# Two side columns spread over the partitions by matmuls and ScalarE copies in place of a GpSimd broadcast

## The edit

The GpSimd broadcast of `sides_sb` into `ut` is taken out. In its place TensorE multiplies a row of ones (1 x 128) with four pieces of 512 columns of `sides_sb` into three PSUM banks, ahead of everything else that it does, and ScalarE copies each piece from PSUM to `ut`, ahead of its first check of the ring. The fourth piece reuses the bank of the first. The transfer of `sides` becomes the first on ScalarE's queue, where it was the sixth. VectorE sets the row of ones before `xr_sb`, and ScalarE waits for both before it issues the remainder's transfers.

```diff
--- before.py
+++ after.py
@@ -78,6 +78,8 @@
 WO_AT = W2_AT + L3
 WR_AT = WO_AT + 1
 SMALL = WR_AT + L1
+
+SPREADS = 2 * ROWS // GC
 
 FIRST_CUTS = (0, 4, 8, 16, 24, 32, 40)
 FIRST = list(zip(FIRST_CUTS, FIRST_CUTS[1:]))
@@ -150,6 +152,7 @@
         biases_landed = sem("biases_landed")
         blocks_cleared = sem("blocks_cleared")
         blocks_set = sem("blocks_set")
+        sides_spread = sem("sides_spread")
         ut_spread = sem("ut_spread")
         mix_step = sem("mix_step")
         l0_ready = sem("l0_ready")
@@ -229,18 +232,19 @@
                 nc.gpsimd.tensor_copy(w2_sb[rows, L3 * q:L3 * q + L3],
                                       small_sb[rows, W2_AT:W2_AT + L3]).then_inc(blocks_set, 1)
                 nc.gpsimd.tensor_copy(wo_sb[rows, q:q + 1], small_sb[rows, WO_AT:WO_AT + 1]).then_inc(blocks_set, 1)
-            pool.wait_ge(blocks_set, 2 * Q)
-            pool.wait_ge(sides_landed, 16)
-            nc.gpsimd.partition_broadcast(ut[:, :, :].rearrange("p k n -> p (k n)"), sides_sb[:, :]).then_inc(ut_spread, 1)
 
         @block.scalar
         def _(act):
+            act.dma_start(sides_sb[:, :], sides).then_inc(sides_landed, 16)
             act.dma_start(small_sb[:, :], small).then_inc(small_landed, 16)
-            act.wait_ge(ones_set, 1)
+            act.wait_ge(ones_set, 2)
             for g in range(GROUPS):
                 act.dma_start(xr_sb[32 * g:32 * g + REM, :], x_rem[:, GC * g:GC * g + GC]).then_inc(rem_landed, 16)
-            act.dma_start(sides_sb[:, :], sides).then_inc(sides_landed, 16)
             act.dma_start(bias_sb[:, :], biases).then_inc(biases_landed, 16)
+            spread = ut[:, :, :].rearrange("p k n -> p (k n)")
+            for k in range(SPREADS):
+                act.wait_ge(sides_spread, k + 1)
+                nc.scalar.copy(spread[:, GC * k:GC * k + GC], bc[:, k % 3]).then_inc(ut_spread, 1)
 
             def sum_low(buf, a, b, place):
 
@@ -301,6 +305,13 @@
                     pe.wait_ge(l2_ready, s + 1)
                     nc.tensor.matmul(sums, wo_sb[:, :], l2[:, 0:m], start=False, stop=True).then_inc(hy_done, 1)
 
+            pe.wait_ge(sides_landed, 16)
+            pe.wait_ge(ones_set, 2)
+            for k in range(SPREADS):
+                if k >= 3:
+                    pe.wait_ge(ut_spread, k - 2)
+                nc.tensor.matmul(bc[:, k % 3], ones_row[:, 0:P], sides_sb[:, GC * k:GC * k + GC],
+                                 start=True, stop=True).then_inc(sides_spread, 1)
             pe.wait_ge(small_landed, 16)
             pe.wait_ge(rem_landed, 16 * GROUPS)
             for g in range(FULL):
@@ -312,6 +323,7 @@
                     pe.wait_ge(w_split, 2 * (u // (WT // UT)) + 2)
                 multiply(ft[:, 0], u, u % BUFFERS, UT * u, UT, GC, u == UNITS - 1)
             pe.wait_ge(ones_set, 3)
+            pe.wait_ge(ut_spread, SPREADS)
             pe.wait_ge(biases_landed, 16)
             pe.wait_ge(blocks_set, 2 * Q)
             with pe.Fori(1, FULL) as r:
@@ -355,8 +367,8 @@
 
         @block.vector
         def _(dve):
+            nc.vector.memset(ones_row[:, :], 1.0).then_inc(ones_set, 1)
             nc.vector.memset(xr_sb[:, :], 1.0).then_inc(ones_set, 1)
-            nc.vector.memset(ones_row[:, :], 1.0).then_inc(ones_set, 1)
             nc.vector.memset(ones_col[:, :], 1.0).then_inc(ones_set, 1)
 
             def split_weights(i):
@@ -422,7 +434,7 @@
                 if UT * u in FIRST_CUTS:
                     dve.wait_ge(first_landed[FIRST_CUTS.index(UT * u)], 16)
                 convert(u, u % BUFFERS, UNIT * u, UNIT * (u + 1), u >= BUFFERS)
-            dve.wait_ge(ut_spread, 1)
+            dve.wait_ge(ut_spread, SPREADS)
 
             with dve.Fori(1, FULL) as r:
                 for u in range(UNITS):
```

## What the kernel has to compute

```python
def _L0_rec_ref(us, them, w_in, b_in, W_ft, b_ft, W1, b1, W2, b2, Wo, bo):
    w = w_in @ W_ft + b_ft
    b = b_in @ W_ft + b_ft
    l0 = us * jnp.concatenate([w, b], axis=1) + them * jnp.concatenate([b, w], axis=1)
    l0 = jnp.clip(l0, 0.0, 1.0)
    l1 = jnp.clip(l0 @ W1 + b1, 0.0, 1.0)
    l2 = jnp.clip(l1 @ W2 + b2, 0.0, 1.0)
    return l2 @ Wo + bo
```

## Baseline

| | |
|---|---|
| median time of three runs | 123.57 us |
| time of the profiled execution | 123.22 us |
| span of the profiled execution | 121.4 us |
| TensorE busy | 94.7 us (78%) |
| VectorE busy | 77.4 us (64%) |
| ScalarE busy | 77.2 us (64%) |
| GpSimd busy | 4.7 us (4%) |
| DMA moved | 44.85 MB, mean 369 GB/s |
| DMA's share of the chain that ended last | 66% |

### One profiled run, no edit

One profiled execution on the slowest core, in us unless ns is written; L12 is line 12 of the kernel. 1 busy time (PEld: TensorE's weight loads), 2 busy tenths in 40 slices (PEclk: granted clock), 3 DMA queues, 4 the chain that ended last, 5 costly groups with the idle time before them and its releaser, 6 DMA issues.

```text
span 121.4 us, 1596 instructions
## 1 busy us (share of the span) xinstructions
PE 94.7 (78%) x542; PEld 71.6 (59%) x542; DVE 77.4 (64%) x154; ACT 77.2 (64%) x59; POOL 4.7 (4%) x15
## 2 busy tenths in 40 slices
PE   0005991888886987999996979999879799899951
PEld 0003760555544865676574756766759598888940
DVE  2444082999999987457265983572759756835551
ACT  0432062966967749687695796976967899995000
POOL 1410600000000000000000000000000000000000
PEclk9999999999999999999999999999999999999996
DMA  3999999999999999999999999999999999970000
GB/s 81 424 407 402 453 432 432 432 432 421 426 432 410 426 407 432 432 432 426 432 421 432 432 432 432 426 432 426 426 432 402 421 423 407 399 249 1 0 0 9
DMA packets 4691, 44.85 MB, mean 369 GB/s; under 512 B 550, under 2 KB 939, under 8 KB 1867
## 3 DMA queue, kind: packets, MB, share of 16 engines
q1 hardware_dynamic: 4472, 44.57, 87.5%
q10 hardware_dynamic: 212, 0.19, 0.7%
HBM read 44.75 MB, written 0.00 MB: 369 GB/s over the span
## 4 chain that ended last, share of the span: by engine, by line
DMA 66%; PE 16%; DVE 7%; issue 7%; SPq 2%; ACT 0%; ACTq 0%; DVEq 0%
DMA x_ring<-x_main 49%; DMA x_ring<-x_last 17%; PE ft L273 7%; PE ft L274 6%; DVE x_unit L378 3%; PE bc L284 1%; PE bc L299 1%; SPq L181 1%; PE bc L295 1%; DVE mixed L398 1%; DVE by_us L393 1%; SPq L180 1%; DVE by_them L395 1%; DVE w_low L372 0%; PE bc L302 0%
## 5 line engine op out<-in xcount | busy, mean ns | idle before, releaser
L248 ACT ACTIVATE low_copy<-x_ring 128x4096 uint8<-128x4096 uint16 (+7 forms) x29 | 74.1, 2555 | 29.8 <-DMA x_ring<-x_main 27.3
L273 PE MATMUL ft<-x_unit,w_high 128*128 128x512 f32 (+1 forms) x200 | 71.2, 371 | 12.6 <-DVE x_unit L378 12.4
L274 PE MATMUL ft<-x_unit,w_low 128*128 128x512 f32 (+1 forms) x200 | 67.5, 352 | 0.0
L378 DVE CAST x_unit<-x_ring 128x1024 fp32r<-128x1024 f32 (+3 forms) x84 | 51.0, 662 | 21.0 <-DMA x_ring<-x_main 18.7
L273 PEld LDWEIGHTS ft<-x_unit,w_high 128*128 128x128 f32 x200 | 38.4, 192 | 26.8 <-DVE x_unit L378 9.2
L274 PEld LDWEIGHTS ft<-x_unit,w_low 128*128 128x128 f32 x200 | 38.5, 193 | 4.2
L281 PE MATMUL ft<-xr_sb,small_sb 9*128 9x512 f32 (+1 forms) x10 | 2.1, 947 | 10.3 <-DMA xr_sb<-x_rem 10.3
L281 PEld LDWEIGHTS ft<-xr_sb,small_sb 9*128 9x128 f32 x10 | 1.2, 311 | 10.5 <-issue 10.3
L372 DVE TENSOR_TENSOR w_low<-w_sb,w_cut 128x512 fp32r<-128x512 f32 x10 | 6.8, 685 | 0.0
L368 DVE TENSOR_SCALAR w_cut<-w_sb 128x512 uint32<-128x512 uint32 x10 | 4.2, 421 | 3.0 <-DMA w_sb<-w_main 3.0
L248 ACT ACTIVATION_READ_ACCUMULATOR low_copy<-x_ring 128x1 f32 (+1 forms) x29 | 5.4, 187 | 0.0
(11 more groups left out here) (22 smaller groups left out, 15.2 us busy)
## 6 DMA issues: line engine op xcount, KB each, us to landing
x_ring<-x_main SPq DMA_DIRECT2D x14, 2048.0 KB, 20.7
x_ring<-x_last SPq DMA_DIRECT2D x2, 2048.0 KB, 20.5
x_ring<-x_last SPq DMA_DIRECT2D x3, 1024.0 KB, 18.5
x_ring<-x_main SPq DMA_DIRECT2D x2, 1024.0 KB, 10.0
w_sb<-w_main SPq DMA_DIRECT2D x1, 2048.0 KB, 11.5
x_ring<-x_last SPq DMA_DIRECT2D x1, 768.0 KB, 20.0
x_ring<-x_last SPq DMA_DIRECT2D x1, 640.0 KB, 17.1
w_sb<-w_main SPq DMA_DIRECT2D x1, 512.0 KB, 3.9
```

Source lines behind the costliest of these rows:

```text
L248: nc.scalar.activation(low_copy[:, buf, 0:b - a], low, ACT.Copy, accum_out=place).then_inc(checked, 1)
L273: nc.tensor.matmul(bank, w_high[:, w0 + t], x[:, t], start=False, stop=False)
L274: mm = nc.tensor.matmul(bank, w_low[:, w0 + t], x[:, t], start=False, stop=stop and t == tiles - 1)
L378: nc.vector.tensor_copy(x_unit[:, buf, 0:b - a], x_ring[:, a:b]).then_inc(converted, 1)
```

## On the chip

New time over old: 1.0042, so close to no change.

The changed kernel takes 124.09 us, the median of ten runs (123.86 to 124.50), beside 123.65 us for the kernel before (ten runs, 123.24 to 123.77). The ratio is 1.0042, with a 95% interval of 1.0027 to 1.0056. So it is slower by 0.44 us. For the last kernel among the experiments, two of eleven executions were disturbed (125.39 and 125.71 us, the latter the traced one), so medians are compared throughout.

The account below looks back on a forecast made before the run. The prediction took the kernel as bound by its transfers until 94.43 us and by TensorE after that. Its terms summed to 0.0 us, give or take 0.2, on the path that sets the end: 123.5 us, range 122.8 to 124.1.

Parts of the forecast that it names:

- a sum of 0.0 us on the path that sets the end: Whole kernel: removed broadcast costs nothing today, added work falls into idle time; 0.0 us, give or take 0.2.
- the likeliest outcome: Whole kernel: time within 0.5% of the kernel before, chance 0.76.
- The step that failed: ScalarE's queue: remainder's transfers follow the side columns, maybe some tenths later; the ring's stream doesn't wait for them.
- The removed broadcast: GpSimd, 11.93 to 14.22 us: costs nothing today, since its result's first reader starts at 42.5 us, 28 us later.
- The new work falls into idle time: First 12 us: TensorE does nothing until 10.35 us; ScalarE's 5.59 idle us absorb its delayed first check.
- about 3 forecast: Start of the kernel: side columns land at about 3 us, so TensorE is done at 7 to 11 us.
- the estimate of 4 to 8 us: TensorE's head: four new products share one row strip and run one after the other, 4 to 8 us.
- ScalarE's first check: After ScalarE's four copies: held back from 7.95 to about 11 us, ending before the next data at 15.54 us.

Follow-up runs that it names:

- the last kernel among the experiments: The kernel before, GpSimd still spreading, plus side columns first on ScalarE's queue, two memsets swapped and four unread products on TensorE: 123.91 us beside 123.47, ratio 1.0045.

## Afterwards

### Why the prediction was right on the spread and wrong on the sum

The forecast was 123.5 us, with 122.8 to 124.1 us as its range, and a sum of 0.0 us on the path that sets the end, give or take 0.2. The change measured 0.44 us slower (ratio 1.0042, 1.0027 to 1.0056), at 124.09 us. That is more than twice the 0.2 us that the sum allowed. The range still held the time, by 0.01 us, and so did the likeliest outcome, within 0.5%; but no term of the sum had a cost of this kind in it, so that is luck.

**The main cause: the moved transfer.** Putting the side columns first on ScalarE's queue makes the small weights and the remainder late and puts their packets into the ring's saturated stream. Before, 152 of that queue's 212 packets started in the first 5 us, and the 128 of the small weights from 1.75 to 3.83 us, 75 of them before the DMA engines were full at 3 us; with the change 34 of the 212 did, and the small weights' ran from 3.94 to 7.17 us. With only that transfer moved (and two memsets of VectorE swapped), the kernel took 123.83 us beside 123.57 (ratio 1.0018, 1.0006 to 1.0029). With everything else of the change kept and the small weights first again, it took 123.59 us beside 123.47 (ratio 1.0006, 0.9992 to 1.0021). Over four pairs of kernels that differ in this order (two of them in the memsets too), it cost 0.24 us on average: 0.26, 0.36, 0.32 and, where the remainder is left out, 0.03 us.

**The step that failed.** The forecast put the moved transfer at nothing: the remainder's transfers may land some tenths later, and the ring's stream doesn't wait for them. They landed 3.0 us later (TensorE's first sums at 13.39 us instead of 10.35), and the small weights 4.0 us later (8.53 instead of 4.50). The ring's stream waits on no semaphore of theirs, true, but it shares the 16 DMA engines with them. That the order costs time, 0.26 us with the transfer moved alone, is shown by the runs. How it does so is not settled. The ring's bytes up to 15 us (4.99 MB instead of 5.08, 0.2 us at 428 GB/s) fit the pair of traces, but two kernels with the small weights first (123.65 and 123.59 us) had also only 4.96 and 4.98 MB. What the traces do separate is the time after the first instruction fetch, which is a 16 KB packet on one of the 16 DMA engines and costs that engine 1.56 us; a landing waits for the last of them. Near 39.5 us, ahead of that fetch in all kernels, the slots landed no later with the side columns first (39.50 to 39.63 us, beside 39.54 to 39.82). Near 89 us they landed later (89.69 to 89.78 us in three kernels, beside 89.08 to 89.48 in four), since the fetch hit an engine in the middle of the pack and not one of the earliest. Why that engine is early with one order and not with the other is open, and a fourth kernel with the side columns first, traced in a disturbed execution, had 89.51 us. The Trainium skill, "DMA: Bandwidth & Descriptors", section "Queues, rings and completion order", says that each DMA engine takes turns between the queues that have work for it, packet by packet; the trace agrees in that ScalarE's packets run between those of the ring (141 from 5 to 10 us).

**The second, smaller cause, which the forecast didn't have.** The four spreading products make TensorE's instruction stream 16 instructions longer and more with their waits. That moves a second instruction fetch from 94.5 to 91.5 us, in front of the landing on which the rest hangs. The move was seen in every kernel that had the longer stream, four idle products alone among them (91.60 us). In time it is worth 0.10 us on average, 0.2 us where the side columns also go first, and next to nothing where they don't; with the idle products alone 123.65 us beside 123.57 (1.0000 to 1.0026). The traces go the same way: behind the fetch at 91.5 us the next landing was 0.32 us later than its 4.9 us pace in the changed kernel, and 0.00 and 0.07 us in two kernels with the small weights first. That the fetch moves is shown; that its move explains the rest of the loss fits the runs and isn't proved by them.

**What was right.** The removed broadcast was worth nothing: its result waited 28 us for a reader, and no time outside the span was gained (1.8 us in both profiled executions). The new work falls into idle time: the side columns were there at 2.62 us (about 3 forecast), the products took 7.19 us, within the estimate of 4 to 8 us (four blocks of 2.09 us, its upper end, are 8.4), ScalarE's first check began at 10.33 us (about 11 forecast) and its second at 15.49 us, on time. With the moved transfer and four unread products put into the kernel before, and GpSimd still spreading, the full loss was there: 123.91 us beside 123.47. So the spread itself adds nothing that can be seen, and on average of four pairs 0.05 us, within the noise. Its fitting into 10 us of idle TensorE was argued from the right rows; what was left out is that a trivial number of bytes, 0.19 MB on that queue, isn't trivial when moved into a full stream.

**What the pair of traces overstates.** The two profiled executions differ by 0.95 us, twice the medians' difference, and the landings part at 46 us by 0.66 us. There a fetch hit the earliest DMA engine in one and one in the middle of the pack in the other. The kernel before has executions from 123.22 to 124.00 us; its traced one was the lowest of all, so a part of the 0.95 us is the choice of the execution.

### What to carry to other kernels

Where a kernel is bound by a saturated stream, try small transfers in the time before the stream is full: look at the packets of each queue by stretches of 5 us, and put the transfer with most packets first (here 128 packets of small weights), not the one whose reader was just moved forward. Here that was worth 0.24 us of 124. A transfer can lengthen the path when its packets share engines with the stream that sets the end, even if nobody on the chain waits for it. Before a few instructions are added to a long engine stream, look where its instruction fetches fall against the landings that matter.

### What the runs showed of the hardware that was not expected

- A 16 KB instruction fetch took 1.10 us on its DMA engine and made the next ring packet take 1.08 us instead of 0.61: 1.56 us lost on one of 16 engines, and 0.6 and 1.2 us on a landing (before and after the change), depending on how late that engine was already.
- The engine that the first fetch hit was within 0.06 us of the earliest in all four kernels with the small weights first, and 0.22 to 0.43 us behind it in three with the side columns first (0.08 in the disturbed execution of a fourth).
- The engines' lags don't even out while the stream is full: in the kernel before, the spread from the earliest to the last was 0.95 to 0.97 us from 14 to 39 us, and after the fetch it stayed at 1.45 to 1.48 us to 92 us.
- One transfer of 8 KB put in front of one of 112.5 KB delayed the use of the latter by 4.0 us, though it was issued only 0.6 us later (1.31 instead of 0.73 us). The first ring packets start at 1.8 to 1.9 us, the small weights' at 1.75 us before and at 3.94 us after.
- One row of 512 f32 columns spread over 128 partitions by TensorE took 1.8 us (7.19 us for four), against 2.29 us for GpSimd's broadcast of all 2048 columns (spans on GpSimd are rough in the profile).
